# Expert tiles in the order of their first row's batch, with mixing's way in and the final sums inside the expert stages

### What is the reference?

```
x = x + attn_a(_layernorm(x))      # qkv, rms norms, rope, relu features, per-head k^T v, projection, rms norm
x = x + ffn(_layernorm(x))
x = x + attn_b(_layernorm(x))      # k, v, r from x and the token before; wkv scan over the sequence; projection
x = x + ffn(_layernorm(x))

# ffn: N = 8 experts, top K = 2 for each token, D = 128, H = 256
scores = x @ Wr.T + br;  w = softmax(scores)
idx = top_k(scores + biases_N, 2);  val = w[idx] / sum(w[idx])
a, b = split(x @ Wl1[n] + bl1[n])
y[n] = (silu(a) * b) @ Wl2[n] + bl2[n]
out = sum over the two chosen n of val * y[n]
```

### Which lines change?

1. `place` keeps, beside the count of rows so far per expert, a copy of it after each batch (`seen_by`), and `plan` makes the table in another order: a tile belongs to the batch of its first row, and tiles go by batch, then by expert. After the first 8m + 7 tiles (`needed(m)`) all rows of batches 1 to m are done. `plan` has three products on PE in the place of reductions on DVE, and builds its constant matrices in the first call.
2. In the last round of `experts(FIRST)` (tiles 60 to 70) SP loads batch 1's results behind the tile load of step 59 of the loop and batch 2's behind the last tile load; ACT weighs them in steps 1, 2, 6 and 7; `combine` of both is on DVE, in steps 2, 3, 7 and 8, and batch 1's moments in step 4, its shift in step 10.
3. In `experts(SECOND)` the first round is code of its own. In rounds 1 to 4 (counted from 0) SP loads x3 and results of batch 1 to 4 behind the sixth reload and stores the sums at the round's end; DVE sums in the last two steps (`final_sums`: copy of the gates, then eight fused multiply-adds per half batch). Batches 5 and 6 are summed in steps 2, 3 and 5, 6 of the last round; 7 and 8 after it. ACT weighs nothing there any more, and the 16 loads of x3 ahead of the stage are gone.

The names in the rows of code order below: `xmid`, `xold` sums of the residual, `qkv` and `expo` the buffers of results, `rope_c` that of x3.

The diff, cut to these parts:

```diff
+                def landed(n, tiles):
+                    for i in range(SLOTS):
+                        sp.wait_ge(y_stored[i], n * (16 * XPARTS * (STEP // SLOTS)) + 16 * (XPARTS * (f * uses(SLOTS, i) + -(-(tiles - i) // SLOTS)) + 1))
                 if f == FIRST:
+                    with sp.Fori(0, LAST) as n:
+                        for i in range(STEP):
+                            reload(n, i)
+                    landed(0, needed(1))
                     for c in range(HALVES):
                         load_results(c, back_x[c], results_in[c])
+                    for i in range(FINAL - SLOTS):
+                        reload(LAST, i)
+                    landed(0, needed(2))
+                    load_sums(1)
+                    landed(0, TILES_RUN)
+                else:
+                    for i in range(STEP):
+                        reload(0, i)
+                    for n in range(1, LAST):
+                        for i in range(STEP):
+                            reload(n, i)
+                            if i == STEP // 2:
+                                landed(n, needed(1) - STEP)
+                                load_final(n, 0)
+                        store_final(n, 0, n)
+                    load_final(LAST, 0)
+                    for i in range(FINAL - SLOTS):
+                        reload(LAST, i)
+                        if i == 2:
+                            landed(0, needed(6))
+                            load_final(6, 2)
+                    store_final(5, 0, 5)
+                    landed(0, needed(7))
+                    load_final(7, 0)
+                    store_final(6, 2, 6)
+                    load_final_x(8, 2)
+                    landed(0, TILES_RUN)
+                    load_final_y(8, 2)
+                    store_final(7, 0, 7)
+                    store_final(8, 2, 8)
...
+            def load_final_x(m, i):
+                for c in range(HALVES):
+                    sp.dma_start(final_x[i + c], rows(x3_dram, m * HALVES + (c - HALVES))).then_inc(final_in[i + c], 16)
+            def load_final_y(m, i):
+                for c in range(HALVES):
+                    load_results(m * HALVES + (c - HALVES), final_y[i + c], final_in[i + c])
+            def load_final(m, i):
+                load_final_x(m, i)
+                load_final_y(m, i)
+            def store_final(m, i, count):
+                for c in range(HALVES):
+                    sp.wait_ge(final_ready, FINAL_FIRST + count * HALVES + (c + 1 - HALVES))
+                    sp.dma_start(rows(out, m * HALVES + (c - HALVES)), final_out[i + c][:]).then_inc(out_stored[i + c], 16)
+            def load_sums(m):
+                for c in range(HALVES):
+                    sp.wait_ge(xsum_ready[c], m)
+                    sp.dma_start(xin[c][:], rows(x1_dram, m * HALVES + c)).then_inc(x_loaded[c], 16)
+                    load_results(m * HALVES + c, back_x[c], results_in[c])
...
-            for b in (1, 2):
-                for c in range(HALVES):
-                    combine(c, b, b % 2)
...
+                        if left == FINAL and f == FIRST:
+                            if i == 1:
+                                act.wait_ge(gates_ready, 1)
+                                take_gates(1)
+                            if i in (1, 2):
+                                weigh(i - 1, 1)
+                            if i == 6:
+                                act.wait_ge(weighted[HALVES - 1], 1)
+                                take_gates(2)
+                            if i in (6, 7):
+                                weigh(i - 6, 2)
+                            if i == 7:
+                                act.wait_ge(weighted[HALVES - 1], 2)
...
+                nc.tensor.matmul(ps_group, seen_by[:], ones_bf[:, 0:1], start=True, stop=True)
                 nc.tensor.matmul(ps_count, ones_bf[:], seen[:], start=True, stop=True).then_inc(count_ready, 1)
+                pe.wait_ge(started_ready, f + 1)
+                nc.tensor.matmul(ps_ends[:, 0:1], band[:, 0:GROUPS - 1], started[:], start=True, stop=True)
+                nc.tensor.matmul(ps_ends[:, 1:2], stride[:, 0:GROUPS - 1], started[:], start=True, stop=True).then_inc(ends_ready, 1)
+                pe.wait_ge(past_ready, f + 1)
+                nc.tensor.matmul(ps_row, jump[0:GROUPS - 1, :], past[0:GROUPS - 1, :], start=True, stop=True)
+                nc.tensor.matmul(ps_expert, advance[0:GROUPS - 1, :], past[0:GROUPS - 1, :], start=True, stop=True).then_inc(entries_ready, 1)
...
+                nc.vector.tensor_tensor(seen_by[:, bass.ds(at, NE)], seen[:], seen_new[:], ALU.add)
...
+            def combine(c, b, s):
+                dve.wait_ge(x_loaded[c], b * 16 + 16 * BATCH)
+                dve.wait_ge(weighted[c], b)
+                y = back_x[c].rearrange("p (j k) d -> p j k d", k=TOPK)
+                total = xsum[s][c]
+                nc.vector.tensor_tensor(total[:], xin[c][:], y[:, :, 0, :], ALU.add).then_inc(first_added[c], 1)
+                dve.wait_ge(first_added[c], b)
+                nc.vector.tensor_tensor(total[:], total[:], y[:, :, 1, :], ALU.add).then_inc(xsum_ready[c], 1)
...
+            def final_sums(m, c, i, use):
+                if c == 0:
+                    dve.wait_ge(final_ready, m * HALVES + (FINAL_FIRST - HALVES))
+                    settle(nc.vector.tensor_copy(gate[:].rearrange("p (j k) -> p j k", k=TOPK), gate_all[:, bass.ds(m * BT - BT, BT), :]))
+                y = final_y[i].rearrange("p (j k) d -> p j k d", k=TOPK)
+                dve.wait_ge(out_stored[i], use * 16)
+                dve.wait_ge(final_in[i], use * 32)
+                for k in range(TOPK):
+                    for j in range(TPC):
+                        col = (c * TPC + j) * TOPK + k
+                        last = nc.vector.scalar_tensor_tensor(final_out[i][:, j, :], y[:, j, k, :], gate[:, col:col + 1],
+                                                              (final_out if k else final_x)[i][:, j, :], ALU.mult, ALU.add)
+                    if k == 0:
+                        settle(last)
+                last.then_inc(final_ready, 1)
...
+                def steps(n, left, batch=None):
                     e = read(mybir.EngineType.DVE, tile_expert[0:1, bass.ds(n * STEP, min(STEP + 4, left))], NE - 1)
                     for i in range(min(STEP, left)):
                         if i + 2 < left:
                             gate(n, i + 2)
+                        if left == FINAL and f == FIRST and i == FINAL - 1:
+                            scales_in(BATCH + 1)
                         add_bias(n, i, e[i])
                         if i + 3 < left:
                             place_rows(n, i + 3)
                         if i + 4 < left:
                             take_bias(i + 4, e[i + 4])
+                        if left == FINAL and f == FIRST:
+                            if i in (2, 3):
+                                combine(i - 2, 1, 1)
+                            if i == 4:
+                                way_in_moments(1, 1)
+                            if i in (7, 8):
+                                combine(i - 7, 2, 0)
+                        elif left == FINAL:
+                            if i in (2, 3):
+                                final_sums(5, i - 2, i - 2, 5)
+                            if i in (5, 6):
+                                final_sums(6, i - 5, HALVES + i - 5, 1)
+                        elif batch is not None and i + HALVES >= STEP:
+                            final_sums(batch, i + HALVES - STEP, i + HALVES - STEP, batch)
...
+                if f == FIRST:
+                    with dve.Fori(0, LAST) as n:
+                        steps(n, 2 * STEP)
+                else:
+                    steps(0, 2 * STEP)
+                    with dve.Fori(1, LAST) as n:
+                        begin()
+                        steps(n, 2 * STEP, n)
                 steps(LAST, FINAL)
+                if f == SECOND:
+                    for c in both:
+                        final_sums(7, c, c, 6)
+                    for c in both:
+                        final_sums(8, c, HALVES + c, 2)
...
-            way_in_moments(1, 1)
-            scales_in(BATCH + 1)
...
-            dve.wait_ge(final_x_in, 16 * CHUNKS)
-            for chunk in range(CHUNKS):
-                n, i = divmod(chunk, RING)
-                y = final_y[i].rearrange("p (j k) d -> p j k d", k=TOPK)
-                dve.wait_ge(out_stored[i], (n + 1) * 16)
-                dve.wait_ge(final_in[i], (n + 1) * 16)
-                for j in range(TPC):
-                    last = nc.vector.scalar_tensor_tensor(final_out[i][:, j, :], y[:, j, 0, :], gate_all[:, chunk * TPC + j, 0:1],
-                                                          final_x[chunk][:, j, :], ALU.mult, ALU.add)
-                last.then_inc(final_first, 1)
-                dve.wait_ge(final_first, chunk + 1)
```

(2 more changed lines are left out.)

185 lines of the change are left out of this document (82 added, 103 removed).

### Where does the old version spend its time?

One profiled execution on the slowest core, in us unless ns is written; L12 is line 12 of the kernel. 1 busy time (PEld: TensorE's weight loads), 2 busy tenths in 40 slices (PEclk: granted clock), 3 DMA queues, 4 the chain that ended last, 5 costly groups with the idle time before them and its releaser, 6 DMA issues.

```text
span 1165.8 us, 19612 instructions
## 1 busy us (share of the span) xinstructions
PE 806.7 (69%) x4462; PEld 648.4 (56%) x4463; DVE 708.4 (61%) x2518; ACT 595.5 (51%) x1656; POOL 794.8 (68%) x1131
## 2 busy tenths in 40 slices
PE   3688978866069999995356656775511999999800
PEld 1566766655059999984123333443310899999800
DVE  5598898865525554542177888778850455545437
ACT  2787776642024343331588898887610433343324
POOL 2017788776738888888310788898886688888840
PEclk9797788765579999997578788877755999999965
DMA  6023323222446666651312333311373566666439
GB/s 185 19 57 89 91 88 93 68 73 69 111 122 183 181 185 181 181 154 38 104 40 73 95 102 99 106 51 45 91 198 90 167 179 186 184 179 181 115 123 315
DMA packets 159969, 142.62 MB, mean 122 GB/s; under 512 B 17539, under 2 KB 132876, under 8 KB 159792
## 3 DMA queue, kind: packets, MB, share of 16 engines
q1 hardware_dynamic: 121744, 70.98, 22.1%
q10 hardware_dynamic: 20448, 37.23, 10.8%
q0 software_dynamic: 17728, 33.88, 8.8%
HBM read 93.47 MB, written 50.37 MB: 123 GB/s over the span
## 4 chain that ended last, share of the span: by engine, by line
PE 36%; POOL 19%; DVE 15%; ACT 12%; issue 11%; DMA 6%; SPq 0%; POOLq 0%; DVEq 0%; ACTq 0%; another core or an unknown queue 0%
PE banks L1008 12%; POOL result_dram L525 8%; PE banks L1028 6%; POOL queue_dram L513 6%; POOL spacer L501 5%; PE banks L891 4%; PE banks L917 3%; DVE stats L1181 3%; ACT hmix L613 2%; PE banks L905 2%; PE banks L1063 2%; PE banks L1064 2%; DMA out<-xmid 2%; ACT qkv L748 2%; DMA result_dram<-ytile,result_row 2%
## 5 line engine op out<-in xcount | busy, mean ns | idle before, releaser
L513 POOL DMA_INDIRECT queue_dram<-hffn,place_i x256 | 290.7, 1135 | 158.4 <-remote 114.9
L525 POOL DMA_INDIRECT result_dram<-ytile,result_row x284 | 279.1, 983 | 85.2 <-issue 38.1
L1008 PE MATMUL banks<-xt,tile_up 128*128 128x256 f32 x1136 | 273.7, 384 | 7.9 <-DVE gated L1316 7.9
L706 ACT ACTIVATE gated<-banks,tile_bias 128x256 f32<-128x256 f32 x284 | 119.3, 471 | 248.6 <-PE banks L1008 210.7
L1008 PEld LDWEIGHTS banks<-xt,tile_up 128*128 128x128 f32 x1136 | 207.8, 193 | 32.0 <-issue 6.6
L1316 DVE SCALAR_TENSOR_TENSOR gated<-banks,tile_bias,gated 128x256 f32<-128x256 f32 x284 | 124.3, 479 | 124.1 <-ACT gated L706 122.4
L501 POOL MEMSET spacer<- 128x256 f32 x540 | 183.2, 339 | 0.2
L1028 PE MATMUL banks<-wdown_sb,gated 128*128 x1136 | 151.2, 277 | 1.3 <-DVE ytile L1324 1.3
L1028 PEld LDWEIGHTS banks<-wdown_sb,gated 128*128 128x128 f32 x1136 | 139.6, 193 | 1.9 <-issue 1.6
L891 PE MATMUL banks<-k_sb,hmix 128*128 128x128 f32 x128 | 29.9, 379 | 124.8 <-ACT hmix L613 95.8
L1305 DVE SCALAR_TENSOR_TENSOR result_row<-xtile,expert_all 128x2 int32<-128x2 f32 x142 | 31.3, 220 | 127.8 <-DMA result_dram<-ytile,result_row 81.7
(11 more groups left out here) (200 smaller groups left out, 1566.9 us busy)
## 6 DMA issues: line engine op xcount, KB each, us to landing
tile_up<-w_up ACTq DMA_DIRECT2D x142, 256.0 KB
xtile<-queue_dram SPq DMA_DIRECT2D x142, 130.0 KB
qkv<-result_dram SPq DMA_DIRECT2D x24, 512.0 KB, 4.7
x_dram<-xres SPq DMA_DIRECT2D x32, 256.0 KB, 3.1
result_dram<-ytile,result_row POOLq DMA_INDIRECT x284
xin<-x SPq DMA_DIRECT2D x16, 256.0 KB, 4.9
xold<-x SPq DMA_DIRECT2D x16, 256.0 KB, 4.1
queue_dram<-hffn,place_i POOLq DMA_INDIRECT x256, 2.5
```

What stands on the lines that cost most here:

```text
L513: nc.gpsimd.indirect_dma_start(queue_dram, bass.IndirectOffsetOnAxis(ap=place_i[s][:, at:at + 1], axis=0), hffn[s][c][:, j, :], None).then ...
L525: nc.gpsimd.indirect_dma_start(result_dram, bass.IndirectOffsetOnAxis(ap=result_row[i % SLOTS][:, h:h + 1], axis=0), ytile[i % SLOTS][:, h ...
L706: last = nc.scalar.activation(gated[i % GSLOTS][:, h, :], ps_up[i % 2][:, h, :], ACT.Silu, bias=tile_bias[i % STEP][:, h:h + 1])
L1008: last = nc.tensor.matmul(ps_up[i % 2][:, h, :], tile_up[i % WSLOTS][:, h * P:(h + 1) * P], xt[i % 2][:], start=True, stop=True)
```

### What were the times without the change?

| | us |
|---|---|
| median of 3 runs | 1166.48 (1165.36 to 1169.23) |
| the profiled execution | 1167.67 |
| its span, first to last instruction | 1165.8 |
| busy: PE, DVE, ACT, POOL | 806.7, 708.4, 595.5, 794.8 |
| granted TensorE clock, mean (1 = 2.4 GHz, 0.5 = 1.2 GHz) | 0.820 |

### What was predicted before the run?

PE and POOL were taken to bound the expert stages, POOL ending last, with stretches behind where one or both idle. 1167.67 - 27.9 + 1.5 - 29.7 + 19 = 1130.6 us, stated as 1130, range 1112 to 1147 us.

### What happened to the run time?

Change in run time: -3.3%.

| | before | after | forecast |
|---|---|---|---|
| median, us | 1166.67 (1164.87 to 1169.23, 8 runs) | 1128.88 (1124.08 to 1131.93, 8 runs) | 1130 (1112 to 1147) |
| ratio | | 0.967 (95%: 0.965 to 0.9689) | |
| the profiled execution, us | 1167.67 | 1126.32 | |
| its span, us | 1165.8 | 1124.5 | |

A forecast was written before the change was run, and what follows sets the result against it.

The forecast's parts named there:

- Way in, to the scan: Way in of mixing, batches 1 and 2: scan of the keys at 552.2 us, 27.9 us saved, bounds 24 and 30.
- From here on everything moves with it: Behind the scan: each later step waits for data or a queue, not a time, so mixing changes by 0.
- Order and plan: Order of tiles and plan: one more DVE operation in place(), 1.5 us added; the longer plan costs nothing.
- Tail: After the last scatter: only batch 8 is left to sum, 29.7 us saved, give or take 1.5 us.
- Batches 1 to 3 in the second stage: Round ends: DVE's sums delay PE and POOL, 2.4 us first, then 3.7 us each, 9.8 us in sum.
- the 5.0 us of lateness: Second stage, round ends: a gate due at 5.68 us begins at 10.65 us, so PE waits 3.0 us.
- rival 1: Second stage: the lead covers nearly all, below 9 us paid, PE keeps its clock; 1112 to 1120 us, chance 0.18.
- What holds PE back: Expert stages: PE gets ahead 0.107 us per tile until six result tiles are full, then POOL holds it back.
- hidden, at worst barely: Second stage, mid round: a batch's 1.57 MB load takes 4.4 to about 9 us, next tile due in 8.5 + 2.8.
- Tile 66: After round 4: batch 5's loads go ahead of this tile's load, 5.5 us more; 7.1 us paid for the round.
- Scatters beside the sums: Second stage: a POOL scatter that meets a two-operand DVE operation waits 0.14 us; 1 us in all.
- Rival 4: Second stage: every DVE sum shuts POOL out for its whole length, 29 us for 1 us; 1158 us, chance 0.03.

The follow-up runs named there:

- experiment 3: The changed kernel with twelve buffers of result_row in the place of six, loads, sums and SyncE's order untouched: 1117.5 us (ratio 0.9572).

### Why the forecast held, and which steps did not

- **Way in, to the scan**: -26.7 us for -27.9. From table load to scan 12.80 us (12.55 said). The last silu ended 3.2 us later in the stage than before, where I had put 2.2: a landing under batch 2's load held DVE for 2.84 us ahead of the moments. It is a wait of the same kind as in the second stage.
- **"From here on everything moves with it"** failed: mixing gave back 5.0 us. I had costed the stretch behind the scan at zero without asking what else would change its phase. In medians the way in is worth 20.3 us, 7.6 less than forecast. Why mixing gave it back is not shown: the 5.37 us scatter goes with it, its cause is open.
- **Order and plan**: +1.5 us said, -2.4 us measured (0.0003 to 0.003 of the time). The added operation of `place` does not show; the sign was wrong, the size is near what a run can tell.
- **Tail**: -29.7 said, -30.1 measured. From SyncE's load of the last results (1113.07 us) to the end it is 11.4 us, where I had said 12.
- **Batches 1 to 3 in the second stage**: 9.8 us said, 3.7 measured. The failed step is the 5.0 us of lateness. The gate of tile 26 begins 8.50 us after the step's start (950.27 to 958.77 us), not 10.65 us, so it is 2.8 us late. 1.4 us of the difference is the read, which I had priced by a wait for ACT (0.86 us of idle DVE for 2.28 us), and the rest is overlap between DVE's operations. PE waited 0.86 us for 3.0 us, and its clock stayed at 1.00 from 956 to 964 us. That part of rival 1 was right. (My sum also went on with 5.0 us where the line ahead of it had come to 4.7 us.)
- **What holds PE back**, the ring of six result tiles: wrong in the kernel before. All 31 waits of DVE for a landing in its second stage stand ahead of `place_rows`, none ahead of `add_bias`. The six row buffers, needed three tiles earlier, capped the lead, and experiment 3 shows what that was worth: 6.7 us at the scan.
- **Their loads, "hidden, at worst barely"**: wrong in kind. I compared a load's arrival with its own due time and never asked whose transfers it slows. The landing of a scatter is one, and DVE waits for it.
- **Tile 66**: 7.1 us said, 7.7 at tiles 62 to 64 measured, and 6.6 us gone when SyncE's order is turned round. PE waited 7.07 us for the tile; the clock fell during the wait (0.77 from 1072 to 1076 us) and stayed at 0.50 until 1084 us. The mechanism was as told.
- **Scatters beside the sums**: 1 us said; the 142 scatters of the stage took 140.2 us in all, 139.2 before.
- **Rival 4**, a scatter shut out by each sum for its whole length, did not come true (the one at 956.40 us took 1.19 us). The 5.37 us scatter stands in mixing, beside operations that the change did not add.
- In medians three terms were off, and they cancel: 7.6 us too much hoped for at the way in, 5.2 us too much feared for the final sums, 3.9 us too much for the order and plan. That the total came within 1.1 us is luck; that the direction and the two large savings came out is not.

### What carries over to other kernels?

Before loads are moved under a stage, ask which short transfers of that stage somebody waits for, and how long ahead: a burst of 1.57 MB made landings come 5 to 6 us behind their scatter, while the same bytes in four pieces between the tile loads, with the tile loads of the last round first, left the stage 2.4 us longer than before. When a consumer is moved from the last landing to an engine's last operation, that engine's lead becomes worth time, and a small ring (here six buffers of 1 KB with row numbers) that capped the lead unnoticed should be looked for. Put a queue's urgent load ahead of the store that waits for a computation, never behind it. Before an edit is credited with a change, look for the same change in traces of kernels that lack the edit.

### What did the runs show of the hardware?

A scatter lands later beside a burst of loads. In the second stage before, DVE's waits for a landing end 1.3 to 3.7 us behind the scatter; in rounds 1 to 4 of the changed kernel 4.9 to 6.3 us, and with the loads in pieces 3.3 to 5.1 us. Undisturbed, in the kernel before, the second scatter of tile 30 ends at 1003.36 us and DVE goes on at 1005.53 us, 2.2 us later:

```profile
1002.38 0.98 POOL L525 DMA_INDIRECT result_dram<-ytile,result_row  x1 [0.17 <-DVE ytile L1324]
```

```profile
1005.53 0.22 DVE L1305 SCALAR_TENSOR_TENSOR result_row<-xtile,expert_all 128x2 int32<-128x2 f32 x1 [0.48 <-DMA result_dram<-ytile,result_row]
```

In the changed kernel the second of tile 16 ends at 938.22 us, with batch 1's loads in flight, and DVE goes on at 944.50 us, 6.3 us later:

```profile
937.24 0.98 POOL L566 DMA_INDIRECT result_dram<-ytile,result_row  x1 [0.17 <-issue]
```

A scatter of POOL can be shut out for longer than one operation of DVE. In five traces a scatter that began 0.09 us behind the first of four overlapping DVE operations took 5.37 us and ended 0.8 us behind the fourth; in two others it began at the same point of the same four and took 1.97 us. A scatter that begins during the second of them (as at 668.32 us, 1.79 us long) gets in at its end. The Trainium skill, SBUF — State Buffer, section "SBUF: two separate sides", has whoever comes first keep the port for its whole instruction; the 1.97 us agree, and the 5.37 us are more than that rule gives, since POOL was not let in between. What decides between the two is open.
